# A transformer block on one core: the first 23 row maxima shared by ACT and DVE, the rotation summed out of PSUM, the normalisation in other blocks, and parts and rows in another order

## The chip, the cores and the metric

The kernel runs on one core of a Trainium2 chip. The engines are PE (matrix products), DVE and ACT and POOL (element by element), and SP, which here only starts transfers (DMAs); ACT can start them too. The metric is the time of one execution on the device in microseconds. An execution is told by the time from its first to its last instruction (its span) and by its own time, which lies a little above.

## The reference

The program computes one block: a layer norm with modulation, attention with rotary positions, a second layer norm, and a mixture of 16 experts of which 4 are weighted per token. Two sequences of 1024 tokens, 128 channels, 16 heads of 8.

```python
mod = (_silu(L0_c) @ L0_wmod).reshape(L0_c.shape[0], 6, 1, -1)
sa, ca, ga, sb, cb, gb = (mod[:, 0], mod[:, 1], mod[:, 2], mod[:, 3], mod[:, 4], mod[:, 5])
ga = (2 * (ga >= 0) - 1) * jnp.maximum(jnp.abs(ga), 0.25)
gb = (2 * (gb >= 0) - 1) * jnp.maximum(jnp.abs(gb), 0.25)
h = _layernorm(x, axis=-1) * (1 + ca) + sa
# attention of h
q = (x @ Wq.T + bq).reshape(B, T, H, D)      # k, v alike
q = apply_rope(q)                            # [x1*cos - x2*sin, x1*sin + x2*cos]; k alike
scores = jnp.einsum('bthd,bshd->bhts', q, k) / np.sqrt(D).astype(x.dtype)
attn = jax.nn.softmax(scores, axis=-1)
out = jnp.einsum('bhts,bshd->bthd', attn, v).reshape(B, T, C)
return out @ Wo.T + bo
# then
x = x + ga * attention
h = _layernorm(x, axis=-1) * (1 + cb) + sb
x = x + gb * _L0_ffn_ref(h, ...)             # router, top 4 of 16, two layers an expert with gelu
```

## The kernel before

Each engine has its own program in one order, written by hand; semaphores (`wait_ge`, `then_inc`) tie them together. The order in which instructions stand on an engine is the order in which they run.

**Blocks.** The 2048 tokens are four blocks of 512 (`TB`), two a sequence. Attention runs in 16 steps (`NSTEP`): a step is one block of queries by one group of four heads.

**Prologue.** DVE takes the statistics of the tokens and normalises the first sequence (`statistics`, `normalise`), POOL takes the power for the deviation, ACT normalises the second (`normalise_late`). PE turns the blocks (`transpose_x`), ACT modulates them (`modulate_h`), PE projects queries and keys (`project`), each once as it is and once with the halves of a head swapped. DVE makes the rotation from both (`rope`: two products into `rope_a` and `rope_b`, and their sum `roped`). So that bfloat16 products give the precision of float32, each of the eight results, k = 0 to 7, is cut into three bfloat16 parts: ACT copies the high part (`first_parts`), POOL subtracts (`take_rest`), ACT copies the middle (`middle_parts`), POOL subtracts again (`low_parts`). SP stores the parts as rows in DRAM (`store_keys`, `store_queries`; a part stands in up to three of six rows), and loads them back in the layout of a step (`stage`: `Qs` and `Ks`, 48 rows of partitions at 0 and again at 64, one half of the keys each). The second sequence's rows are stored from ACT's queue, nine DMAs (`store_rows`).

**The fill.** Softmax needs each query's maximum before the exponential. For 128 queries of one head (a tile, 16 a step) `max_tile` computes 1024 scores into two banks of PSUM, in two matmuls that take partitions 0 to 47 and 64 to 111 of the array side by side, and `maxima` reduces them on DVE. Step 0 cannot begin without its 16 maxima, and each step takes the later maxima of the step behind it (`SKEW` = 7 of the one after). So 16 + 7 = 23 maxima stand before the loop; I call that stretch the fill. `keep_busy` are matmuls whose result nobody reads. With the 16th maximum POOL splits the negated maxima (`split_shift`), DVE turns them (`turn_shift`), SP stores and loads them as two further rows of `Qs` (`bring_shift`).

**The loop.** `pe_step` sends 32 scores (`score`), 16 maxima tiles and the products with the values in a fixed pattern (`TILES_AT`, `PRODUCTS_AT`); ACT takes the exponentials (`act_step`), DVE the maxima (`dve_step`). Behind it come the output projection, the router and the experts, which the change leaves alone.

## Time and profile before

| | us |
|---|---|
| median of 3 runs | 566.71 |
| lowest, highest | 566.54, 569.1 |
| the profiled execution | 566.08 |
| its span | 564.3 |

The profile is of one execution. Its page gives the busy time of each engine and its share of the span; the timeline lists instructions in order of time, merged where they are alike (xN); a row begins with its start and its length. Mean granted clock of PE over the span: 0.993 of full speed.

### The profile page before, as it was taken

To read this page: it belongs to the slowest core of one execution; us is meant where nothing else is said; L and a number is where in the kernel's file an instruction comes from. 1 tells how busy PE (TensorE), PEld (TensorE's weight loads), DVE (VectorE), ACT (ScalarE), POOL (GpSimd) and SP (SyncE) were. 2 spreads that over 40 slices of the span, in tenths; PEclk is the share of its full clock that TensorE was granted. 3 is DMA by queue.
4 is the path that set the end of the run, shared out by engine and by line. 5 is a ranking of instruction groups with operands and counts; after the bars stand their busy time and mean duration, and the time that the engine had idled before them with its cause. 6 is when DMAs were issued, how large, how long until landed. Compare 5 with 4: busy or idle time off the path is not lost.

```text
span 564.3 us, 11567 instructions
## 1 busy us (share of the span) xinstructions
PE 538.7 (95%) x4155; PEld 267.6 (47%) x4155; DVE 525.8 (93%) x757; ACT 467.8 (83%) x827; POOL 163.5 (29%) x210
## 2 busy tenths in 40 slices
PE   4869999999999999999999999899999999999997
PEld 3436522222222222222222224467887788778885
DVE  8989999999999999999999996589899999989996
ACT  2641499999999999999999996777887899979996
POOL 2676105422446244224422445000070010000000
PEclk9979999999999999999999999999999999999999
DMA  6279431453244324532442253033631359522332
GB/s 213 50 188 313 99 91 29 113 114 89 44 98 115 92 42 97 114 93 43 96 116 89 49 164 118 2 118 113 197 96 56 120 150 307 151 77 93 100 88 76
DMA packets 53426, 62.28 MB, mean 110 GB/s; under 512 B 7388, under 2 KB 35340, under 8 KB 53368
## 3 DMA queue, kind: packets, MB, share of 16 engines
q1 hardware_dynamic: 50920, 58.39, 38.8%
q10 hardware_dynamic: 2448, 3.15, 1.5%
q8 instruction: 33, 0.54, 0.4%
q14 instruction: 25, 0.20, 0.1%
HBM read 45.20 MB, written 16.25 MB: 109 GB/s over the span
## 4 chain that ended last, share of the span: by engine, by line
PE 76%; DVE 12%; ACT 6%; issue 2%; POOL 1%; DMA 1%; SPq 0%; DVEq 0%; ACTq 0%; POOLq 0%
PE bank_o L1446 25%; PE bank_e L1428 14%; PE bank_m L1418 10%; DVE g_sb L1310 5%; PE bank_m L1622 3%; PE bank_m L1624 3%; PE bank_m L1623 3%; ACT g_hi L991 3%; DVE g_lo L1318 3%; PE bank_e L1635 3%; PE bank_e L1632 3%; PE bank_e L1633 2%; PE bank_e L1513 2%; PE bank_o L1455 2%; ACT oT L914 1%
## 5 line engine op out<-in xcount | busy, mean ns | idle before, releaser
L1113 DVE TENSOR_REDUCE neg_max<-bank_m 128x1 f32<-128x1024 f32 x256 | 295.3, 1218 | 6.3 <-PE bank_m L1418 3.1
L907 ACT ACTIVATE prob<-bank_e 128x512 f32<-128x512 f32 x480 | 259.6, 598 | 34.0 <-PE bank_e L1428 28.3
L1446 PE MATMUL bank_o<-prob,Vs 128*32 128x256 f32 (+1 forms) x1968 | 158.1, 399 | 0.9
L1418 PE MATMUL bank_m<-Ks,Qs 48*128 48x512 bf16 x512 | 127.2, 385 | 5.6 <-DMA Ks<-k_rows 3.9
L1428 PE MATMUL bank_e<-Qs,Ks 50*128 50x512 bf16 x480 | 125.7, 384 | 0.3 <-ACT prob L907 0.3
L991 ACT CAST g_hi<-g_sb 128x512 fp32r<-128x512 f32 x128 | 78.5, 625 | 19.7 <-DVE g_sb L1310 15.4
L1318 DVE TENSOR_TENSOR g_lo<-g_sb,g_hi 128x512 fp32r<-128x512 f32 x128 | 83.2, 691 | 6.3 <-ACT g_hi L991 1.3
L977 ACT ACTIVATE g_sb<-bank_m,bias 128x512 f32<-128x512 f32 x128 | 84.3, 687 | 3.8 <-PE bank_m L1624 3.8
L1446 PEld LDWEIGHTS bank_o<-prob,Vs 128*32 128x32 f32 x1968 | 40.8, 108 | 96.8 <-ACT prob L907 81.9
L1310 DVE TENSOR_TENSOR g_sb<-g_sb,cb 128x512 f32<-128x512 f32 x124 | 80.6, 691 | 5.3 <-ACT g_sb L977 4.1
L1428 PEld LDWEIGHTS bank_e<-Qs,Ks 50*128 50x128 bf16 x480 | 26.9, 93 | 99.3 <-ACT prob L907 97.1
L1622 PE MATMUL bank_m<-h_hi,w_hi 128*128 128x512 f32 x128 | 51.0, 398 | 0.0
L1624 PE MATMUL bank_m<-h_hi,w_lo 128*128 128x512 f32 x128 | 49.9, 390 | 0.0
L1623 PE MATMUL bank_m<-h_lo,w_hi 128*128 128x512 f32 x128 | 49.9, 390 | 0.0
L741 POOL TENSOR_TENSOR Vs<-v_all,bv_sb 128x256 f32<-128x256 f32 x16 | 11.6, 725 | 130.1 <-PE bank_o L1446 130.0
L759 POOL TENSOR_TENSOR rden_p<-sums_sb,neg_one 128x16 f32<-128x16 f32 x14 | 40.8, 2914 | 2.4 <-ACT sums_sb L920 2.4
L1632 PE MATMUL bank_e<-g_hi,w_hi 128*128 128x512 f32 x96 | 38.1, 397 | 1.0 <-ACT g_hi L991 1.0
L1635 PE MATMUL bank_e<-g_lo,w_hi 128*128 128x512 f32 x96 | 38.0, 395 | 0.0
L1633 PE MATMUL bank_e<-g_hi,w_lo 128*128 128x512 f32 x96 | 37.4, 390 | 0.0
L1418 PEld LDWEIGHTS bank_m<-Ks,Qs 48*128 48x128 bf16 x512 | 26.3, 95 | 9.4 <-issue 7.0
L1622 PEld LDWEIGHTS bank_m<-h_hi,w_hi 128*128 128x128 f32 x128 | 24.0, 188 | 7.0 <-issue 2.0
L1624 PEld LDWEIGHTS bank_m<-h_hi,w_lo 128*128 128x128 f32 x128 | 24.0, 188 | 5.1
(183 smaller groups left out, 516.4 us busy)
## 6 DMA issues: line engine op xcount, KB each, us to landing
cb<-comb_rows SPq DMA_DIRECT2D x62, 256.0 KB, 3.3
Qs<-q_rows SPq DMA_DIRECT2D x32, 192.0 KB, 3.9
Ks<-k_rows SPq DMA_DIRECT2D x31, 192.0 KB, 4.5
raw_w<-in_w SPq DMA_DIRECT2D x32, 128.0 KB, 2.7
high_rows<-high_w SPq DMA_DIRECT2D x16, 256.0 KB, 2.0
low_rows<-low_w SPq DMA_DIRECT2D x16, 256.0 KB, 2.7
w_hi<-high_rows SPq DMA_DIRECT2D x16, 256.0 KB, 4.2
w_lo<-low_rows SPq DMA_DIRECT2D x16, 256.0 KB, 4.8
```

The lines of the kernel that those rows point to most:

```text
L907: act.activation(prob[:, at:at + wide, :], bank_e[:, bank * TB:(bank + wide) * TB].rearrange("p (a t) -> p a t", t=TB), ACT.Exp, scale=flo ...
L977: act.activation(g_sb[:, q, c, :], bank_m[q][:, c * TB:(c + 1) * TB], ACT.Gelu, bias=bias[p][:, c:c + 1]).then_inc(gelu_ok, 1)
L991: act.copy(g_hi[:, q, c, :], g_sb[:, q, c, :]).then_inc(ghi_ok, 1)
L1113: dve.tensor_reduce(neg_max[q][:, r:r + 1], bank_m[r % 2][:, :], AX.X, ALU.max, negate=True).then_inc(max_ok, 1)
L1310: dve.tensor_tensor(g_sb[:, q, c, :], g_sb[:, q, c, :], weights, ALU.mult).then_inc(gc_ok, 1)
L1318: dve.tensor_tensor(g_lo[:, q, c, :], g_sb[:, q, c, :], g_hi[:, q, c, :].bitcast(F32), ALU.subtract).then_inc(glo_ok, 1)
L1418: mm = pe.matmul(bank_m[r % 2][:, half * TB:(half + 1) * TB], Qs[q][rows, hh, t * P:(t + 1) * P], Ks[q][rows, hh, :], start=True, stop=True)
L1428: pe.matmul(bank_e[:, bank * TB:(bank + 1) * TB], Ks[p][rows, hh, at * P:(at + 1) * P], Qs[p][rows, hh, :], start=True, stop=True).then_in ...
L1446: mm = pe.matmul(bank_o[hh * VW:(hh + 1) * VW, cols], Vs[p][:, half * (KT // 2) + at, hh, :], prob[:, (phase * UNITS + u) % RING, cols], s ...
L1622: pe.matmul(bank, w_hi[p][:, 0, chunk], h2_hi[:, cols], start=True, stop=False)
L1623: pe.matmul(bank, w_hi[p][:, 0, chunk], h2_lo[:, cols], start=False, stop=False)
L1624: pe.matmul(bank, w_lo[p][:, 0, chunk], h2_hi[:, cols], start=False, stop=True).then_inc(h_mm, 1)
```

## The change

Four things are changed, all ahead of the main loop.

1. *The first 23 maxima.* PE computes the scores with the first half of the keys (A, 512 columns, 48 rows) and, in one matmul of 112 rows, the second half minus the first (B - A): the new tile `diff_k` holds the negated first half at rows 0 to 47, zeros to 63 and the second half from 64. ACT writes relu(B - A) to SBUF (`take_over`), DVE adds A and takes the maximum, negated (`tensor_tensor_reduce`). Three pairs of banks and three buffers (`over`) go round instead of two. ACT negates step 0's keys (`negate_first`), POOL two heads of step 1's (`negate_next`).
2. *The rotation.* The first product stays in PSUM, in the projection's own bank; the sum reads it there. `project` waits for the sum where it waited for the product.
3. *The normalisation* goes in groups of 4, 4 and 8 tiles; only two of the six modulation vectors are computed first, the others behind projection 0, copied by ACT (`other_modulation`).
4. *Order.* Parts are cut in another order; the second sequence's rows are stored from SP's queue, keys in two halves (12 DMAs); two value projections and six `keep_busy` stand ahead of the fill, one `keep_busy` a tile in it; the gates are made by POOL in step 2; constants are loaded later.

On DVE, at the seam of rotation and fill, before (`neg_max` are the maxima, negated; a number behind a name is its buffer):

```order
L1084 SCALAR_TENSOR_TENSOR rope_a<-bank_m1,bqk_sb,cos_sb 128x512
L1087 SCALAR_TENSOR_TENSOR rope_b<-bank_m1,bqk_sb,sin_sb 128x512
L1094 TENSOR_TENSOR roped<-rope_a,rope_b 128x512
L1108 COPY raw_a<-bank_e 128x256
L1113 TENSOR_REDUCE neg_max0<-bank_m0 128x1
L1113 TENSOR_REDUCE neg_max0<-bank_m1 128x1
```

and the same place now:

```order
L1196 SCALAR_TENSOR_TENSOR bank_m1<-bank_m1,bqk_sb,cos_sb 128x512
L1199 SCALAR_TENSOR_TENSOR rope_b<-bank_m1,bqk_sb,sin_sb 128x512
L1206 TENSOR_TENSOR roped<-bank_m1,rope_b 128x512
L1227 ISA over0,neg_max0<-bank_m1,over0 128x512
L1227 ISA neg_max0 128x1
L1227 ISA over1,neg_max0<-bank_e,over1 128x512
L1227 ISA neg_max0 128x1
L1227 ISA over2,neg_max0<-bank_m0,over2 128x512
```

The copy is gone from DVE, one instruction a maximum became two, and three banks go round.

On SP, from the last stores of the first sequence's keys to the shift of step 0 (`shift_rows`), before:

```order
L397 DMA k_rows<-k_part 96x1024
L417 DMA Qs<-q_rows 48x4x512
L425 DMA Ks<-k_rows 48x4x512
L417 DMA Qs<-q_rows 48x4x512
L425 DMA Ks<-k_rows 48x4x512
L404 DMA q_rows<-q_part 384x1x512
L404 DMA q_rows<-q_part 128x2x512
L404 DMA q_rows<-q_part 128x512
L588 DMA wo_sb<-in_woT 128x128
```

and now, from the same stores, up to the end of the staging of step 1:

```order
L424 DMA k_rows<-k_part 96x1024
L424 DMA k_rows<-k_part 128x3x512
L431 DMA q_rows<-q_part 384x1x512
L424 DMA k_rows<-k_part 128x2x512
L431 DMA q_rows<-q_part 128x2x512
L424 DMA k_rows<-k_part 128x512
L431 DMA q_rows<-q_part 128x512
L437 DMA Qs<-q_rows 48x4x512
L445 DMA Ks<-k_rows 48x4x512
L437 DMA Qs<-q_rows 48x4x512
L445 DMA Ks<-k_rows 48x4x512
L613 DMA diff_k<-k_rows 48x2x512
```

Six stores stand ahead of the staging that were on ACT's queue; six more, and a pair of weight loads, stand behind it and ahead of the shift.

On ACT, ahead of the fill and in its first tiles, now (`over` is the relu of the difference):

```order
L945 ACTIVATE diff_k<-Ks 48x512 x2
L914 CAST q_part<-rest 128x512
L908 CAST q_part<-roped 128x512
L952 ACTIVATE over<-bank_m 128x512
L914 CAST k_part<-rest 128x512
L952 ACTIVATE over<-bank_e 128x512
L927 COPY v_all<-bank_o 128x512
L952 ACTIVATE over<-bank_m 128x512
L914 CAST q_part<-rest 128x512
```

where it had, in the same stretch, only its parts, the values and then the nine stores:

```order
L839 CAST q_part<-roped 128x512
L845 CAST q_part<-rest 128x512
L858 COPY v_all<-bank_e 128x512
L858 COPY v_all<-bank_o 128x512
L858 COPY v_all<-bank_e 128x512
L397 DMA k_rows<-k_part 128x3x1024
```

The evictions now alternate with the last parts and the values. The core of the diff:

```diff
-                    dve.scalar_tensor_tensor(out=rope_a[:, w, :], in0=bank_m[i][:, 0:TB], scalar=bqk_sb[:, 2 * w:2 * w + 1],
+                    dve.scalar_tensor_tensor(out=bank_m[i][:, 0:TB], in0=bank_m[i][:, 0:TB], scalar=bqk_sb[:, 2 * w:2 * w + 1],
...
-                    dve.tensor_tensor(roped[:, n % 2, w, :], rope_a[:, w, :], rope_b[:, w, :], ALU.add).then_inc(rope_sum, 1)
+                    dve.tensor_tensor(roped[:, n % 2, w, :], bank_m[i][:, 0:TB], rope_b[:, w, :], ALU.add).then_inc(rope_sum, 1)
...
             def maxima(m, q, r):
+                g = m * MAXU + r
+                if g < NFILL:
+                    dve.wait_ge(max_mm, g + 1)
+                    dve.wait_ge(max_over, g + 1)
+                    dve.tensor_tensor_reduce(out=over[g % NOVER][:, :], in0=fill_pair[g % 3][:, 0:TB], in1=over[g % NOVER][:, :], scale=-1.0,
+                                             scalar=3.0e38, op0=ALU.add, op1=ALU.min,
+                                             accum_out=neg_max[q][:, r:r + 1]).then_inc(max_ok, 1)
...
             def max_tile(m, q, r, halves=(0, 1)):
+                if g < NFILL:
+                    wait(pe, max_ok, g - 2)
+                    pair = fill_pair[g % 3]
+                    pe.wait_ge(diff_ok, m * HG + hh + 1)
+                    pe.matmul(pair[:, TB:2 * TB], Qs[q][0:HALF + ROWS, hh, t * P:(t + 1) * P],
+                              diff_k[m][0:HALF + ROWS, hh, :], start=True, stop=True).then_inc(diff_mm, 1)
+                    pe.matmul(pair[:, 0:TB], Qs[q][0:ROWS, hh, t * P:(t + 1) * P], Ks[q][0:ROWS, hh, :],
+                              start=True, stop=True).then_inc(max_mm, 1)
+                    return
...
+            def take_over(g):
+                act.wait_ge(diff_mm, g + 1)
+                wait(act, max_ok, g - NOVER + 1)
+                act.activation(over[g % NOVER][:, :], fill_pair[g % 3][:, TB:2 * TB], ACT.Relu).then_inc(max_over, 1)
...
-                        wait(pe, rope_half, 4 * (n - 1) + 2 * i + j + 1)
+                        if j == 0:
+                            wait(pe, rope_sum, 2 * (n - 1) + i + 1)
+                        else:
+                            wait(pe, rope_half, 4 * (n - 1) + 2 * i + 2)
...
             pool.wait_ge(v_ok, 2)
-            for m in range(NBUF - 1):
-                stage_v(0, m, m)
-            gates()
+            pool.wait_ge(vones_ok, NBUF)
+            stage_v(0, 0, 0)
+            pool.wait_ge(staged[1], 64)
+            pool.wait_ge(diff_ok, HG)
+            pool.wait_ge(v_staged, 1)
+            for hh in range(HG // 2):
+                negate_next(hh)
+            pool.wait_ge(diff_ok, HG + HG // 2)
+            stage_v(0, 1, 1)
             split_shift(0)
             for m in range(NSTEP):
+                if m == 2:
+                    gates()
...
-            pe.wait_ge(rope_half, 4 * NBLK)
-            pe.wait_ge(staged[0], 48)
+            project_v(0)
+            project_v(1)
+            pe.wait_ge(mod_ok, 1)
+            keep_busy(6, bank_s[0])
+            pe.wait_ge(rope_sum, 2 * NBLK)
+            pe.wait_ge(raw_ok, 1)
+            pe.wait_ge(mod_rest, 1)
+            pe.wait_ge(staged[0], 32)
+            pe.wait_ge(first_low, 16)
             for r in range(MAXU):
                 if r % BT == 0:
                     pe.wait_ge(first_heads[r // BT], 16)
                 max_tile(0, 0, r)
-                if r in (2, 4, 6, 8):
-                    project_v(r // 2 - 1)
+                if r in (4, 6):
+                    project_v(r // 2)
                 elif r > 8:
-                    keep_busy(3, bank_s[0])
+                    if r == 9:
+                        pe.wait_ge(v_ok, NBLK)
+                    keep_busy(1, bank_o)
             pe.wait_ge(staged[1], 64)
+            pe.wait_ge(diff_in, 16)
             for r in range(SKEW):
                 max_tile(1, 1, r)
-                keep_busy(3, bank_s[0])
-            pe.wait_ge(in_consts, 16 * N_CONST)
+                keep_busy(1, bank_o)
+            pe.wait_ge(max_ok, NFILL)
+            pe.wait_ge(first_other, 16)
             pe_step(0, first=True)
```

## Rows read from the trace of the kernel before

**Rows 1.** the page, busy time of the engines: us (share), instructions

```profile
PE 538.7 (95%) x4155; PEld 267.6 (47%) x4155; DVE 525.8 (93%) x757; ACT 467.8 (83%) x827; POOL 163.5 (29%) x210
```

**Rows 2.** windows: us, PE, PEld, DVE, ACT, POOL busy, PEclk, DMA, GB/s

```profile
30.00:34.60 4.60, 0.77 (x5) 0.41 (x3) 4.47 (x6) 2.04 (x4) 4.60 (x4) 0.97 0.71 178
...
34.60:40.00 5.40, 4.38 (x18) 2.21 (x18) 3.63 (x4) 1.54 (x4) 2.85 (x3) 0.50 0.79 234
...
50.00:56.00 6.00, 6.00 (x43) 4.27 (x42) 6.00 (x7) 0.00 (x0) 2.21 (x9) 1.00 1.08 386
...
76.00:95.00 19.00, 18.77 (x202) 5.12 (x204) 18.74 (x20) 18.07 (x35) 7.06 (x9) 1.00 0.38 85
```

**Rows 3.** timeline, from the first 16 maxima to the first scores

```profile
54.92 0.22 POOL L750 TENSOR_TENSOR shift_parts<-neg_max,ones_w 128x16 bf16<-128x16 f32 x1 [3.38 <-DVE neg_max L1113]
...
55.94 0.20 DVE L1119 STREAM_TRANSPOSE shift_T<-shift_parts 128x32 bf16<-128x32 bf16 x1
...
56.17 0.61 SPq L446 DMA_DIRECT2D shift_rows<-shift_T  x1
...
58.19 0.55 SPq L450 DMA_DIRECT2D Qs<-shift_rows  x2
...
62.67 0.39 PE L1428 MATMUL bank_e<-Qs,Ks 50*128 50x512 bf16 x1
```

**Rows 4.** the first 23 maxima (line L1113, 34 to 64 us)

```profile
L1113 DVE TENSOR_REDUCE neg_max<-bank_m x23: 1183/1224/1226, 35.3 to 61.9; 128x1 f32<-128x1024 f32 x23
```

**Rows 5.** timeline, one tile of the fill on PE, then ACT on scores

```profile
49.62 0.39 PE L1418 MATMUL bank_m<-Ks,Qs 48*128 48x512 bf16 x2
...
49.94 0.94 PE L1513 MATMUL bank_e<-xn,id_f 128*128 128x128 f32 x6
...
67.81 2.78 ACT L907 ACTIVATE prob<-bank_e 128x512 f32<-128x512 f32 x5 [0.50 <-PE bank_e L1428]
```

**Rows 6.** timeline at the first maximum: start us, us, engine, line, what

```profile
30.16 0.61 PE L1410 MATMUL bank_e<-wmod_sb,silu_w 128*128 128x128 f32 x4
...
34.13 0.41 DVE L1108 COPY raw_a<-bank_e 128x256 f32<-128x256 f32 x1
...
34.64 1.04 PE L1418 MATMUL bank_m<-Ks,Qs 48*128 48x512 bf16 x4 [3.87 <-DMA Ks<-k_rows]
...
35.29 1.23 DVE L1113 TENSOR_REDUCE neg_max<-bank_m 128x1 f32<-128x1024 f32 x1 [0.74 <-PE bank_m L1418]
```

**Rows 7.** timeline, PE before the fill: modulation, three projections

```profile
7.91 2.69 PE L1369 MATMUL bank_e<-silu_c,wmod_sb 128*128 128x2 f32 x12 [7.91 <-DVE silu_c L1060]
...
12.58 7.72 PE L1386 MATMUL bank_m<-hT,wqk_sb 128*128 128x512 f32 x16
...
21.61 3.70 PE L1386 MATMUL bank_m<-hT,wqk_sb 128*128 128x512 f32 x8 [0.87 <-ACT hT L832]
```

**Rows 8.** the rotation's operations by line: L1084, L1094

```profile
L1084 DVE SCALAR_TENSOR_TENSOR rope_a<-bank_m,bqk_sb,cos_sb x8: 737/740/751, 14.4 to 31.5; 128x512 f32<-128x512 f32 x8
...
L1094 DVE TENSOR_TENSOR roped<-rope_a,rope_b x8: 692/1080/1691, 16.0 to 32.9; 128x512 f32<-128x512 f32 x8
```

**Rows 9.** timeline, row stores on the ACT and SP queues, a staging load

```profile
46.25 0.42 ACTq L397 DMA_DIRECT2D k_rows<-k_part  x1
...
53.44 1.36 ACTq L404 DMA_DIRECT2D q_rows<-q_part  x2
...
34.33 2.49 SPq L397 DMA_DIRECT2D k_rows<-k_part  x3
...
42.37 0.45 SPq L425 DMA_DIRECT2D Ks<-k_rows  x1
```

**Rows 10.** DMA issues, 0 to 80 us: KB each, us to landing

```profile
q_rows<-q_part ACTq DMA_DIRECT2D x2, 384.0 KB, 6.5
...
Ks<-k_rows SPq DMA_DIRECT2D x5, 192.0 KB, 4.1
```

**Rows 11.** timeline, a tensor_scalar of POOL

```profile
48.47 0.86 POOL L733 TENSOR_SCALAR mag<-mag 128x256 f32<-128x256 f32 x1
```

More of the change, by code:

```diff
@@ L582, in _ @@
                 store_keys(sp, 0, others, part, slice(0, T), rows_out)
+            every = slice(0, H * D)
+            sp.wait_ge(part_lo, 2 * NBLK - 2)
+            for part in range(3):
+                store_keys(sp, 1, every, part, low_keys, rows_late)
+                store_queries(sp, 2, every, part, rows_late)
             sp.wait_ge(rows_out, 16 * 6)
             stage(sp, 1, 1)
[L585 removed]
+            sp.dma_start(diff_k[1][HALF:HALF + ROWS, :, :],
+                         k_rows[0, HG * D:HG * D + HG // 2 * D, :, TB:T].rearrange("(h d) e t -> (d e) h t", h=HG // 2)).then_inc(diff_in, 16)
+            sp.dma_start(Ks[0][HALF:HALF + ROWS, :, :],
+                         k_rows[0, first, :, high_keys].rearrange("(h d) e t -> (d e) h t", h=HG)).then_inc(first_other, 16)
             for part in range(3):
[L587 removed]
+                store_queries(sp, 1, every, part, rows_out)
+            sp.wait_ge(part_lo, 2 * NBLK)
+            for part in range(3):
+                store_keys(sp, 1, every, part, high_keys, rows_late)
+                store_queries(sp, 3, every, part, rows_late)
+            load_raw(sp, 0)
+            bring_shift(sp, 0, 0)
+            stage(sp, 2, 2)
             sp.dma_start(wo_sb[:, :], woT).then_inc(in_consts, 16)
@@ L711, in _ @@
             take_rest(1)
-            for k in range(2, 2 * NBLK):
+            take_rest(2)
+            low_parts(1)
+            low_parts(2)
+            take_rest(3)
+            for k in range(4, 2 * NBLK):
                 take_rest(k)
@@ L874, in _ @@
             first_parts(3)
+            first_parts(4)
             middle_parts(3)
-            for k in range(2 * B, 2 * NBLK):
-                first_parts(k)
-                middle_parts(k)
-                if k == 2 * NBLK - 2:
-                    values(0)
-            for n in range(1, NBLK):
-                values(n)
-            act.wait_ge(part_hi, 4 * B)
-            act.wait_ge(part_mid, 4 * B)
-            act.wait_ge(part_lo, 4 * B)
-            store_rows(act, 1, slice(0, H * D), rows_late)
+            negate_first(0)
+            first_parts(5)
+            negate_first(1)
+            middle_parts(4)
+            first_parts(6)
+            negate_first(2)
+            negate_first(3)
+            middle_parts(5)
+            first_parts(7)
+            take_over(0)
+            middle_parts(6)
+            take_over(1)
+            values(0)
+            take_over(2)
+            middle_parts(7)
+            take_over(3)
+            values(1)
+            take_over(4)
+            take_over(5)
+            take_over(6)
+            values(2)
+            take_over(7)
+            take_over(8)
+            values(3)
+            for g in range(9, NFILL):
+                take_over(g)
             for k in range(3):
@@ L1367, in _ @@
             pe.wait_ge(silu_step, 3)
-            for j in range(6):
+            for j in range(2):
                 mm = pe.matmul(bank_s[0][:, j * B:(j + 1) * B], wmod_sb[:, j, :], silu_c[:, :], start=True, stop=True)
@@ L1401, in _ @@
             project(0)
+            for j in range(2, 6):
+                pe.matmul(bank_s[1][:, B * C + (j - 2) * B:B * C + (j - 1) * B], wmod_sb[:, j, :], silu_c[:, :], start=True, stop=True)
+            pe.wait_ge(silu_wide, B)
+            for b in range(B):
+                mm = pe.matmul(bank_s[1][:, b * C:(b + 1) * C], silu_w[:, b, :], wmod_sb[:, 2, :], start=True, stop=True)
+            mm.then_inc(mod_mm, 1)
             project(1)
@@ L1406, in _ @@
             project(3)
-            pe.wait_ge(mod_ok, 1)
-            pe.wait_ge(silu_wide, B)
-            for b in range(B):
-                mm = pe.matmul(bank_s[1][:, b * C:(b + 1) * C], silu_w[:, b, :], wmod_sb[:, 2, :], start=True, stop=True)
-            mm.then_inc(mod_mm, 1)
             def max_tile(m, q, r, halves=(0, 1)):
                 hh, t = r // BT, r % BT
-                wait(pe, max_ok, m * MAXU + r - 1)
+                g = m * MAXU + r
+                if g < NFILL:
[7 more added lines that the diff above has]
+                    return
+                wait(pe, max_ok, g - 1)
                 for half in halves:
```

188 lines of the change are left out of this document (114 added, 74 removed).

## The prediction

> **What bounds the kernel now.** I began with the page's busy line [rows 1]: PE 95% and DVE 93% of a span of 564.3 us, so over the whole neither has room, and a change can only pay where another engine is idle. The windows [rows 2] show where that is. The steady attention stage (76 to 95 us) keeps PE, DVE and ACT at 18.8, 18.7 and 18.1 of 19 us; nothing in the diff reaches it. The stretch from 34.6 to 62.7 us, which I call the fill, is different: ACT is busy 1.54 of 5.4 us at its start and 0.00 of 6 us between 50 and 56, while DVE and PE stand at 6.00 of 6. In the fill the kernel takes the first 23 row maxima; the first scores of the main loop start behind it, at 62.67 [rows 3]. Each maximum is one TENSOR_REDUCE over 1024 columns of 1.22 us (the line's rows give ns as min/median/max), started from 35.3 to 61.9, thus one per 26.6/22 = 1.21 us [rows 4]. PE goes at the same pace, but half by choice: a tile is 0.32 us of matmuls (49.62 to 49.94) and 0.94 us of warming matmuls that feed nothing [rows 5]. So DVE bounds the fill and PE is filled up to it. Everything behind 62.67 depends on that moment alone: what the change is worth is how far the first score moves.
>
> **Start of the fill.** Before, PE ends its last prologue work at 30.77, then idles 3.87 us until the keys land, and starts at 34.64; DVE's rotation ends about 34.2 and a 0.41 us copy follows it; the first maximum is at 35.29 [rows 6]. In the change PE's chain in front is: the two first of six modulation matmuls, the transposes, projection 0, the other four modulation matmuls and the two wide ones, projections 1 to 3, then value projections 0 and 1 and six warming matmuls. The four cost 8 of 12 pieces of 2.69 us = 1.8 us, the two wide ones 0.61 [rows 6, 7]. They leave the place before projection 0 (12.58) or behind projection 3 and come back between 0 and 1: PE reaches the end of projection 3, now 30.2, at 30.2 - 1.8 + 1.8 + 0.6 = 30.8. Normalising four tiles ahead of the rest can start it up to 1.5 us sooner, and the rotation, whose sum is now written in the same bank so that the next projection waits for it rather than for its first half, can cost as much; I count both at nothing. The projections themselves stay as they are, 3.70 us each with the clock up [rows 7]. Then come 2 x 8 pieces at 0.61/4 = 0.15, 2.4 us, and 12 pieces at 0.94/6 = 0.16, 1.9 us: PE is free at 35.1 (bounds 33 and 36.5). These pieces cover the old idle gap, so the clock, granted at 0.50 in the 5.4 us behind that gap and at 1.00 in the full windows later [rows 2], should stay at its higher level, 2.4 GHz.
>
> DVE is not what this start waits for. The rotation's own sum took 692 to 1691 ns, median 1080, where the operations that read PSUM took 737 to 751 [rows 8]; with one input in PSUM it should take 0.7. The Trainium skill, "SBUF — State Buffer", section "SBUF: two separate sides", says that a DVE operation with two SBUF inputs and a GpSimd operation that reads SBUF hold a shared port in turn, each for a whole instruction. By that rule the spread is GpSimd's, and eight sums save 8 x (1.08 - 0.69) = 3.1 us of DVE; by the rows alone it lies between 0 and that. Either way DVE ends before 35.1, so the sum does not use it.
>
> **The pace of a tile.** The change takes max(A, B) as A + relu(B - A): PE computes A and, over 112 rows, B - A; ACT evicts relu of the difference; DVE adds and reduces 512 columns. On DVE a 512-column operation that reads PSUM takes 0.74 [rows 8]; the order shows a second instruction behind each, the accumulator's read, which the trace does not have: between nothing and the 0.20 of the small transpose [rows 3]. Its first instruction is also new here, bounded by 0.74 and by the 1.22 of the reduction [rows 4]. I take 0.74 + 0.06 = 0.80, at the lower end, since it reads half the columns. PE: two matmuls that can no longer run side by side, 0.16 (half a pair) to 0.39 each [rows 5], taken at 0.22, and one warming matmul of 0.31: 0.75. ACT: five evictions of 512 columns in 2.78 us, so (2.78 - 0.60)/4 = 0.55 [rows 5]. Three buffers turn in PE 0.39 + ACT 0.60 + DVE 0.80 + about 0.5 of hand-overs = 2.3, 0.77 a tile. All near 0.8, against 1.21.
>
> The Trainium skill, "ScalarE: Activation LUTs", section "Rules for kernel authors", says to do relu and max on VectorE, not ScalarE. Followed here it puts the relu on DVE: 0.74 + 0.80 = 1.54 a tile, 23 x 0.33 = 7.6 us worse than before. The window with ACT at 0.00 of 6 us speaks against it, and ACT's 0.55 stays under DVE's 0.80.
>
> But ACT has other work first: behind takeover 0 to 8 stand two middle parts and four value copies, 15 operations x 0.55 = 8.3 us. First DVE operation: 35.1 + 0.4 + 0.6 + 0.3 = 36.4; tile 8 starts at 44.3; tile 15 ends at 44.3 + 7 x 0.8 + 0.8 = 50.7, where it was 54.9 (POOL's release, [rows 3]): 4.2 us sooner.
>
> **What is late next.** From tile 15 the shift of step 0 is split by POOL, turned by DVE, stored by SP and loaded back: before, 54.92, 55.94, 56.17, 58.19, and landed about 2.0 later, 60.2, so 5.3 us, all hidden under the last seven maxima [rows 3]. Now three queues stand in that path.
> SP: nine stores of rows leave ACT's queue, where they took from 46.25 to 54.80, 0.95 us each [rows 9], and, the keys halved, become twelve on SP, six ahead of step 1's staging and six behind. SP's staging ended at 42.8 [rows 9]; SP is free of the keys' stores at 36.8 [rows 9]; six more at 0.8 to 0.95 and the four loads at 0.45 to 0.6 end near 44.5 and lands 4.1 later [rows 10], 48.6. Behind it are two new loads, nine stores and two weight loads, 10 us: SP reaches the shift's store at 54.5 (bounds 53 and 56.5).
> POOL: two negations of step 1's keys wait for that landing. 256 columns took 0.86 [rows 11], so 512 take 1.7 (bounds 0.9 and 2.2): 50.3 and 52.0. Tile 16 waits for the first and is just on time. Behind the second, POOL stages values and splits: 53.3; DVE turns at 53.6, its six last tiles wait behind that turn, and end at 53.6 + 6 x 0.8 = 58.4.
> DMA: the queues ran at 386 GB/s, share 1.08, between 50 and 56 [rows 2]; a store then took 6.5 us to land [rows 10]. The same bytes now pass from 36 on, so it is fuller early and no worse at the shift: I give its two legs the 4.0 us of before. Shift landed 58.5.
> The first score starts when both are there, 58.5 instead of 62.67: 4.2 us. The gates' ten operations move to POOL's step 2, where POOL is busy 7 of 19 us [rows 2]; if that cover were gone they would cost about 6 us. The constants' loads move behind step 2's staging and their waits to the end of the loop: nothing. ACT's row waits go to place 18 of step 0: nothing.
>
> **The sum.** 564.3 - 4.2 = 560.1 span; the profiled execution was 566.08, 1.8 outside its span, so 561.9; the runs' median was 566.71, 0.6 above it: 562.5, against which I state the time. A measurement of this kernel can tell about 0.5%, 2.8 us: faster is below 563.9.
>
> **The rivals.**
> *All queues are kinder* (0.22): small stores issue faster, POOL's negations cost 0.9, PE starts the fill at 33.5. Then tile 15 ends at 49, the fill at 55.5 to 56: 7 us, 559.5. For it: the bounds; against: three estimates must err alike.
> *The shift is late* (0.20): SP reaches it at 56.5 and each of its two legs waits 1 us more behind stores in full DMA queues: 62.5 lands, or the new DVE pair takes 1.0 and the fill ends there. 0 to 2 us gained, 565.6. For it: share 1.08 and 6.5 us to land; against: bytes come earlier.
> *The clock falls in the fill: slower* (0.08). Before, 3.87 us of idle PE were followed by a granted 0.50. In the fill's first nine tiles PE now has 0.44 us of matmuls in 0.9. At 1.2 GHz a tile costs PE 2 x 0.75 = 1.5 us, and it decides as soon as PE's tile is above 1.21, that is below a mean of 0.62. At 0.50 throughout, 36.4 + 23 x 1.5 = 71: 8 us late, 575; for half of the tiles 571. Against: value projections and warming matmuls fill the gaps.
> *It does not do what it says* (0.05): a wait serialises PE, ACT and DVE, 2.3 us less overlap makes 1.2 a tile: 566.7.
> *The forecast* (0.45): 562.5, own range 560 to 564.5.
>
> The range of 8 in 10: 557.5 to 568. Faster: most of 0.45 and all of 0.22, 0.65; within 0.5%: 0.26; slower: 0.09.
>
> **What would show it.** The first score near 58.5; first maximum near 36.4; DVE's new pair near 0.80 a tile behind tile 9; the clock at 1.00 from 31 to 58; tile 16 held by POOL's negation; the last wait before the first score either the last maximum or the shift's load; from there on all rows 4.2 us earlier with equal length. Wrong would be: a clock below 1 in the fill, a pace above 1 us, SP issuing its shift store after 57, or any stage after the first score that changes its length.

## The result and the profile after

The changed kernel took 578.47 us (median of 4 runs, 572.95 to 582.81) against 567.30 of the kernel before beside it (4 runs, 566.54 to 569.1): a ratio of 1.016, interval 1.0082 to 1.0237. I had forecast 562.5. The profiled execution took 578.89 with a span of 577.1, 12.8 more than before. Here and in all experiments the medians hold every run, while the ratios leave out runs more than 1.5% above the fastest of their kernel, so the two need not agree.

From the page of the changed kernel, busy time by engine (us, share, instructions) and the clock that PE was granted in each fortieth of the span, in tenths of 2.4 GHz:

```profile
PE 551.2 (96%) x4111; PEld 265.6 (46%) x4111; DVE 515.2 (89%) x778; ACT 483.1 (84%) x857; POOL 172.6 (30%) x218
...
PEclk9999559999999999999999999999999999999999
```

DVE lost 10.6 us of work and ACT gained 15.3 [rows 1], as the change meant. PE gained 12.5 us with 44 instructions fewer: its instructions were longer. The two fives, slices 5 and 6 (58 to 87 us), say why. Where the 12.8 us arose is seen at the marks between the stages: DVE's turn of the shifts at each step. First before, steps 1 and 2:

```profile
75.96 0.20 DVE L1119 STREAM_TRANSPOSE shift_T<-shift_parts 128x32 bf16<-128x32 bf16 x1
...
94.67 0.20 DVE L1119 STREAM_TRANSPOSE shift_T<-shift_parts 128x32 bf16<-128x32 bf16 x1
```

and the same in the changed kernel (start, length, then engine, line and what), with the first score:

```profile
67.14 0.60 PE L1566 MATMUL bank_e<-Qs,Ks 50*128 50x512 bf16 x1 [0.27 <-DVE neg_max L1227]
...
88.84 0.20 DVE L1238 STREAM_TRANSPOSE shift_T<-shift_parts 128x32 bf16<-128x32 bf16 x1
...
107.72 0.20 DVE L1238 STREAM_TRANSPOSE shift_T<-shift_parts 128x32 bf16<-128x32 bf16 x1
```

The first score came at 67.14 instead of 62.67 [rows 3], 4.5 us late. The turn of step 1 came 12.9 late, that of step 2 13.1 late, and nothing was added behind it. So 4.5 us went ahead of the first score and 8.4 in step 0. The windows (span of the window, its length, busy PE, PEld, DVE, ACT, POOL, the granted clock, DMA share, GB/s) show both:

```profile
49.00:53.80 4.80, 4.80 (x22) 2.07 (x21) 3.59 (x12) 3.01 (x6) 0.00 (x0) 1.00 1.12 167
53.80:56.50 2.70, 1.08 (x6) 0.45 (x6) 0.71 (x4) 0.56 (x2) 2.51 (x2) 1.00 1.10 321
56.50:67.00 10.50, 10.36 (x26) 3.83 (x25) 4.94 (x15) 3.74 (x7) 4.91 (x9) 0.51 0.81 233
67.00:86.00 19.00, 18.86 (x89) 6.28 (x93) 10.01 (x11) 9.73 (x19) 0.00 (x0) 0.50 0.15 19
```

To 56 us the clock is 1.00. PE idles 1.62 us from 54.0 on, and from 56.6 to 87 it is granted 0.50, 1.2 GHz. A window of 19 us of the main loop holds 18.7 us of DVE's work in the steady state [rows 2]; in the one from 67 to 86 us it holds 10.0. The first stage of the loop runs at half speed behind PE.

The fill itself, row by row. First the prologue, POOL's zeroings and the DVE instructions beside them:

```profile
8.61 1.82 POOL L734 MEMSET diff_k<- 32x2048 bf16 x1
10.38 1.88 POOL L735 MEMSET Qs<- 32x2048 bf16 x1
12.21 1.09 POOL L736 MEMSET diff_k<- 32x1024 bf16 x1
...
7.84 2.67 DVE L1164 TENSOR_SCALAR xn<-x_sb,mv,rstd 128x128 f32<-128x128 f32 x4
9.09 1.42 DVE L1178 COPY mod<-bank_e 128x4 f32<-128x4 f32 x1
10.65 2.80 DVE L1164 TENSOR_SCALAR xn<-x_sb,mv,rstd 128x128 f32<-128x128 f32 x4
...
13.51 1.12 PE L1496 MATMUL bank_e<-id_f,xn 128*128 128x128 f32 x4 [1.76 <-DVE xn L1164]
...
26.56 3.70 PE L1510 MATMUL bank_m<-hT,wqk_sb 128*128 128x512 f32 x8 [1.00 <-ACT hT L901]
```

Eight normalised tiles took 5.5 us; PE waited for them, and the third projection began at 26.56 instead of 21.61 [rows 7], 4.95 late. Not all of that is the normalisation. Projection 0 began at 14.41, 1.8 later than before, and took 5.94 us for its eight matmuls where a later projection takes 3.70: its weight loads start 0.85 us apart, the later ones 0.43, though the row of the granted clock reads 1.00 there. In e2, below, which is the same program up to there, projection 0 took 4.69 us and the third began at 25.38, so 1.2 us of it differ from one execution to the next. Then a tile of the fill on PE, and DVE's and ACT's groups in the fill (busy us, mean ns | idle before and releaser):

```profile
49.09 0.38 PE L1548 MATMUL bank_m<-diff_k,Qs 112*128 112x512 bf16 x1
49.41 0.39 PE L1550 MATMUL bank_m<-Ks,Qs 48*128 48x512 bf16 x1
49.72 0.49 PE L1651 MATMUL bank_o<-xn,id_f 128*128 128x128 f32 x2
50.05 0.38 PE L1548 MATMUL bank_m<-diff_k,Qs 112*128 112x512 bf16 x1
...
L1227 DVE CUSTOM_DVE_ANT_0 over<-bank_m,over 128x512 f32<-128x512 f32 x15 | 10.3, 691 | 7.2 <-ACT over L952 7.2
L952 ACT ACTIVATE over<-bank_m 128x512 f32<-128x512 f32 x15 | 9.0, 602 | 6.0 <-PE bank_m L1548 5.9
```

A tile starts every 0.96 us: three starts 0.32 apart on PE. DVE needs 0.69 and waits for ACT, ACT 0.60 and waits for PE. Last, the end of the fill, POOL's two negations, tile 16, and the shift on SP:

```profile
53.99 2.98 POOL L796 TENSOR_SCALAR diff_k<-Ks 48x512 bf16<-48x512 bf16 x2 [9.29 <-DMA Ks<-k_rows]
...
55.65 0.38 PE L1548 MATMUL bank_e<-diff_k,Qs 112*128 112x512 bf16 x1 [1.62 <-POOL diff_k L796]
...
58.28 0.21 DVE L1238 STREAM_TRANSPOSE shift_T<-shift_parts 128x32 bf16<-128x32 bf16 x1 [0.78 <-POOL shift_parts L813]
...
58.52 0.60 SPq L466 DMA_DIRECT2D shift_rows<-shift_T  x1
...
62.30 0.56 SPq L470 DMA_DIRECT2D Qs<-shift_rows  x2
```

### The profile page after: what moved, and what is told of

Same layout as the page of the kernel before. It is cut to its first block, busy times and chain, and to the rows that moved or that the text cites. A ratio compares the mean times of both kernels' runs of the same rounds, so it can differ in the third digit from the quotient of the medians.

```text
span 577.1 us, 11612 instructions
## 1 busy us (share of the span) xinstructions
PE 551.2 (96%) x4111; PEld 265.6 (46%) x4111; DVE 515.2 (89%) x778; ACT 483.1 (84%) x857; POOL 172.6 (30%) x218
## 4 chain that ended last, share of the span: by engine, by line
PE 75%; DVE 11%; ACT 6%; issue 2%; POOL 2%; DMA 2%; SPq 1%; POOLq 0%; ACTq 0%; DVEq 0%
PE bank_o L1584 25%; PE bank_e L1566 14%; PE bank_m L1556 9%; DVE g_sb L1430 5%; PE bank_m L1771 3%; PE bank_m L1773 3%; PE bank_m L1772 3%; ACT g_hi L1105 3%; DVE g_lo L1438 3%; PE bank_e L1784 3%; PE bank_e L1781 2%; PE bank_e L1782 2%; PE bank_o L1593 2%; PE bank_o L1651 1%; ACT oT L1028 1%
## 5 line engine op out<-in xcount | busy, mean ns | idle before, releaser
L1232 DVE TENSOR_REDUCE neg_max<-bank_m 128x1 f32<-128x1024 f32 x233 | 269.2, 1216 | 12.9 <-PE bank_m L1556 9.7
L1584 PE MATMUL bank_o<-prob,Vs 128*32 128x256 f32 (+1 forms) x1968 | 160.3, 404 | 0.8
L1566 PE MATMUL bank_e<-Qs,Ks 50*128 50x512 bf16 x480 | 129.1, 394 | 0.3 <-DVE neg_max L1227 0.3
L1556 PE MATMUL bank_m<-Ks,Qs 48*128 48x512 bf16 x466 | 121.0, 390 | 0.0
L1772 PEld LDWEIGHTS bank_m<-h_lo,w_hi 128*128 128x128 f32 x128 | 24.1, 188 | 4.7
```

Source lines behind the costliest of these rows:

```text
L1232: dve.tensor_reduce(neg_max[q][:, r:r + 1], bank_m[r % 2][:, :], AX.X, ALU.max, negate=True).then_inc(max_ok, 1)
L1556: mm = pe.matmul(bank_m[r % 2][:, half * TB:(half + 1) * TB], Qs[q][rows, hh, t * P:(t + 1) * P], Ks[q][rows, hh, :], start=True, stop=True)
L1566: pe.matmul(bank_e[:, bank * TB:(bank + 1) * TB], Ks[p][rows, hh, at * P:(at + 1) * P], Qs[p][rows, hh, :], start=True, stop=True).then_in ...
L1584: mm = pe.matmul(bank_o[hh * VW:(hh + 1) * VW, cols], Vs[p][:, half * (KT // 2) + at, hh, :], prob[:, (phase * UNITS + u) % RING, cols], s ...
L1772: pe.matmul(bank, w_hi[p][:, 0, chunk], h2_lo[:, cols], start=False, stop=False)
```

## The experiments

Fifteen kernels ran, each beside the kernel before on the same chip; the ratios are to it. In the diffs `...` marks what is left out. Each trace is of one execution.

### Is it the zeroings? (e1, e3)

e1, the changed kernel with them early and as 32-bit words:

```diff
+            for tile in (Qs[0], diff_k[0], Qs[1], diff_k[1]):
+                pool.memset(tile[HALF // 2:HALF, :, :].rearrange("p h t -> p (h t)").bitcast(F32), 0.0)...
             pool.memset(Vs[1][:, :, :, :], 0.0).then_inc(zeroed, 1)
...
-            pool.memset(diff_k[0][HALF // 2:HALF, :, :], 0.0).then_inc(diff_zero, 1)
```

> The changed kernel with one edit: POOL's four zeroings of Qs and diff_k are made as float32 words (half the elements) right after its constants, and none stands between the first deviations. Theory M (these zeroings held DVE's normalisation, xn 0.34 to 1.9 us each): the third projection goes from 26.6 back to about 22, the first maximum from 40.0 to 35.5, the first score from 67.1 to about 62.5. POOL's negation of step 1's keys moves with it, so PE's idle 1.6 us ahead of tile 16 stays and the clock still falls: 578.5 - 4.7 = 574. Rival (the prologue is late for PE's order alone: modulation and turning of block 1 ahead of projection 0): third projection stays at 25 or later, 577 to 578.

Measured: 573.63 us (572.20 to 581.47, 5 runs), ratio 1.0101 (1.0073 to 1.0128). The medians differ by 4.8 us, but the two kernels' intervals overlap, so the times alone do not show the gain. The trace does: PE reaches the fill 3.3 us sooner, at 35.51 instead of 38.78.

```profile
35.51 0.38 PE L1543 MATMUL bank_m<-diff_k,Qs 112*128 112x512 bf16 x1 [0.51 <-DMA diff_k<-k_rows]
```

The traced execution took 581.03; in it the clock fell to 0.50 at 39 us already, in the first tiles, so it tells nothing about the wait before tile 16.

e3, the kernel before with three such zeroings of buffers behind its first deviation:

```diff
                 pool.tensor_tensor(rstd[:, r], veps[:, r], neg_half[:, r], ALU.pow)...
+                if b == 0:
+                    pool.memset(Qs[0][HALF // 2:HALF, :, :], 0.0)...   # and two more
```

> The kernel before with three zeroings added on POOL behind the first deviation (the sizes of the changed kernel: 32 partitions by 2048, 2048 and 1024 bfloat16), nothing else. Theory M: DVE's eight normalisations, 0.34 us each, are held behind them, first projection 3 to 4 us later, and all behind it: 567 + 3 to 4 = 570.5. Rival (no lock: the zeroings run beside DVE): xn stays at 0.34 and only the second deviation is late, 567 within 1 us.

Measured: 571.44 us, ratio 1.0073 (1.0048 to 1.0098), 4.7 us more than before. Its timeline, POOL and DVE at the same moment:

```profile
9.18 1.80 POOL L693 MEMSET Qs<- 32x2048 bf16 x1
...
9.15 5.40 DVE L1057 TENSOR_SCALAR xn<-x_sb,mv,rstd 128x128 f32<-128x128 f32 x8 [0.84 <-POOL rstd L690]
```

and the same eight instructions in the kernel before:

```profile
9.12 2.14 DVE L1049 TENSOR_SCALAR xn<-x_sb,mv,rstd 128x128 f32<-128x128 f32 x8 [0.84 <-POOL rstd L688]
```

So the zeroings on POOL hold DVE's normalisation. SP's wait for them aside, nothing else was added to this kernel, so they cost it 4.7 us. The normalisation is 3.3 of them. Another 1.0 is in projections 0 and 1, which took 8.71 us instead of 7.72 [rows 7], the slow start again. The Trainium skill, "SBUF — State Buffer", section "SBUF: two separate sides", says that a DVE operation in a mode that uses two ports and a GpSimd operation hold a shared port pair in turn, each for the whole instruction. The row agrees: 5.40 us where 2.14 were enough. The prediction used that section for the rotation's sums against GpSimd's reads and did not apply it to the memsets that the change adds.

### Is it the idle time before tile 16? (e2, e10)

e2, the changed kernel with five warming matmuls in that gap:

```diff
+            keep_busy(5, bank_o)
             pe.wait_ge(staged[1], 64)
```

> The changed kernel with five more warming matmuls (10 pieces, 1.6 us) ahead of PE's wait for step 1's keys. Theory I (the clock falls because PE stood idle 1.6 us ahead of tile 16): the clock stays at 1.00, tiles 16 to 22 cost 0.95 instead of 1.69 each, the first score is at about 62.5 and step 0 takes 18.8 instead of 21.7 plus its low stretch: 8 to 12 us less, 566 to 570. Rival T (it falls because a tile's PE work is thinner than before, one warming matmul instead of three, or because of the sum of small gaps): the clock falls all the same, within 2 us of 578.

Measured: 578.71 us (574.08 to 585.21, 4 runs), ratio 1.0204 (1.0137 to 1.0272), no gain. In its trace (574.08) tile 16 follows without a gap and the last seven tiles keep 0.96 us; the clock then fell behind the next wait, which the slow tiles had covered. It had also been low for a while in the first tiles, the first line below, where the changed kernel with the same instructions had kept 1.00:

```profile
40.00:43.00 3.00, 2.67 (x9) 1.59 (x9) 2.15 (x7) 2.57 (x6) 2.59 (x6) 0.59 0.98 315
...
63.68 0.37 PE L1566 MATMUL bank_e<-Qs,Ks 50*128 50x512 bf16 x1 [1.48 <-DMA Qs<-shift_rows]
...
63.00:70.00 7.00, 6.32 (x25) 3.01 (x25) 2.45 (x2) 3.26 (x6) 1.03 (x2) 0.60 0.82 141
70.00:80.00 10.00, 10.00 (x53) 2.54 (x56) 6.32 (x6) 5.47 (x11) 0.00 (x0) 0.50 0.00 0
```

e10, e1 with the loads of step 1 ahead of the six late stores:

```diff
-            sp.wait_ge(part_lo, 2 * NBLK - 2)
-            for part in range(3):
-                store_keys(sp, 1, every, part, low_keys, rows_late)
-                store_queries(sp, 2, every, part, rows_late)
             sp.wait_ge(rows_out, 16 * 6)
             stage(sp, 1, 1)
...
+            sp.wait_ge(part_lo, 2 * NBLK - 2)   # and the six stores
```

> e1 (zeroings early; one warmer a tile) with SP's loads of step 1 and of tile 16's second operand moved ahead of the six late row stores. It takes the wait before tile 16 away (1.6 us in the changed kernel, and some 3 us of stores lie ahead of the loads on SP). Theory T (thin work lowers the clock, the wait before tile 16 does not): the loads land some 3 us earlier, T(0) comes 1.5 us earlier, and the clock falls all the same in the last tiles or in step 0: 571 to 574 us, at most 2 us better than e1 (573.6). Rival I (the idle stretch lowers it): the clock stays and the time is 564 to 566 us. A third outcome, that the late stores now hold the shift or the stage of step 2 back, would show as a wait on a DMA at the first score.

Measured: 571.91 us median of 10, from 564.66 to 581.85; ratio 1.0035 (0.9998 to 1.0072). Against the changed kernel POOL's negations came 7.2 us earlier (46.80 for 53.99; e1's earlier prologue is in this), DVE's turn of the first shift at 52.72 for 58.28, tile 16 did not wait. But PE then idled in front of the first score, and was granted 0.56 behind it (in this trace too the clock had been low in the first tiles, 0.50 from 38 to 40 us):

```profile
60.56 0.37 PE L1560 MATMUL bank_e<-Qs,Ks 50*128 50x512 bf16 x1 [2.77 <-DMA Qs<-shift_rows]
...
60.00:70.00 10.00, 9.44 (x36) 4.44 (x37) 4.12 (x4) 4.73 (x9) 1.21 (x2) 0.56 0.63 98
```

The wait was only moved. The time fell where the theory of thin work had put it (571 to 574), but the trace shows a wait. The earliness that I had forecast for the shift was there, and did not help.

### Is it thin work? (e4, e6, e7, e9)

e4, the kernel before with one warming matmul a tile in place of three:

```diff
-                    keep_busy(3, bank_s[0])
+                    keep_busy(1, bank_s[0])
```

> The kernel before with one warming matmul a tile in the fill instead of three. Theory I (only a stretch without any PE work lowers the clock): PE's tile is 0.32 + 0.31 beside DVE's 1.16, no longer stretch idle than 0.5 us, the clock stays as before and the time is 566 to 567 (DVE's 1.16 for PE's 1.19 a tile is 0.6 us). Rival T (thin work lowers it): the clock stays at or falls to 0.5 in the fill and the main loop's first steps, 572 to 580.

Measured: 573.11 us, ratio 1.0117 (1.0081 to 1.0153). The reduction on DVE still sets the pace, so PE stops for 0.2 to 0.4 us in each tile; behind five such gaps, from 49.7 to 54.2 us, the clock falls and stays down for more than 25 us:

```profile
50.93 0.39 PE L1418 MATMUL bank_m<-Ks,Qs 48*128 48x512 bf16 x2 [0.41 <-DVE neg_max L1113]
...
46.00:52.00 6.00, 4.63 (x28) 2.73 (x28) 6.00 (x7) 0.59 (x1) 5.49 (x9) 1.00 0.99 282
...
54.30:80.00 25.70, 25.70 (x101) 10.41 (x101) 18.73 (x17) 8.09 (x15) 3.75 (x7) 0.50 0.42 107
```

I first read this as "thin work lowers the clock". It shows less: here the work was thin and had gaps. e6 and e7 are e1 with two and three warming matmuls a tile behind tile 9, e9 is e6 with one more in each of the first nine tiles:

```diff
-                keep_busy(1, bank_o)
+                keep_busy(2, bank_o)      # e6, e9; 3 in e7
...
+                    if g < 9:             # e9, between the tile's two matmuls
+                        keep_busy(1, pair)
```

> The kernel with early float32 zeroings (e1) and two warming matmuls a tile behind tile 9 instead of one. At the full clock PE's tile is 0.32 + 0.32 + 0.63 = 1.27, so the fill takes as long as before and the first score comes at about 62. Theory T: more warming work keeps the clock up or brings it back before step 0: 566 to 568. Rival R (the fill's matmuls of few rows keep it low whatever one adds): clock 0.50 through the fill and most of step 0, 574 to 582.

> As e6 with three warming matmuls a tile, as many as the kernel before had. PE's tile is 0.64 + 0.94 = 1.58 at the full clock: 23 tiles end at 35 + 9 + 22 = 66, first score 66. Theory T: the clock is at 1.00 by then and step 0 takes its 18.8: 570. Rival R: 575 and more.

> e6 (the zeroings of POOL early and as words, two warmers a tile behind tile 9 and in tiles 16 to 22) with one more warmer in each of the first nine tiles, between the two matmuls of the tile, into the bank that the second matmul then overwrites. In e6 the granted clock was 0.53 in 38 to 42 us and 0.62 in 42 to 46, behind tiles that PE does in 0.64 us with no warmer. If thin work is what lowers it (theory T): the clock stays at 1.00 there; two tiles and two value products at the low clock took 2.0 us longer than they need, nine warmers cost 9 x 0.32 = 2.9 us of PE where PE is the bound and nothing where ACT is: between 1 us faster and 1 us slower than e6, 563.5 to 566.5 us, and the clock row shows no half level. Rival: the clock falls for another reason (the values' products, the idle time before the fill) and falls all the same: 567 to 569 us, since the warmers then run at half clock.

Measured: e6 565.67 (563.96 to 571.99 in 10 runs), ratio 0.9988 (0.9952 to 1.0024); e7 573.51, ratio 1.0112 (1.0077 to 1.0146); e9 565.71 (565.09 to 566.71 in 12 runs), ratio 0.9969 (0.9956 to 0.9982). With two the tile costs 1.18 us instead of 0.96 and yet the time is 6 us (by the ratios) to 8 us (by the medians) better than e1's. With three PE needs 1.40 a tile and the gain is eaten. e6's clock still fell in the first nine tiles in its profiled run, e9's nowhere. First e6, then e9:

```profile
38.00:42.00 4.00, 4.00 (x13) 2.10 (x12) 2.17 (x7) 2.44 (x5) 2.50 (x6) 0.53 0.99 330
```

```profile
40.00:45.00 5.00, 5.00 (x30) 3.30 (x28) 2.80 (x8) 2.98 (x6) 0.73 (x1) 1.00 0.97 324
...
PEclk9999999999999999999999999999999999999999
```

The runs' clocks of e9 lie between 0.996 and 1.000, and its spread shrank from 8 us to 1.6.

### Everything but the shared maxima (e5, e8)

e5 is the changed kernel with its reductions as before (`NFILL = 0`, three warming matmuls, no take-over, negation or zeroing); e8 the kernel before with the rotation summed out of PSUM:

```diff
-    dve.tensor_tensor(roped[:, n % 2, w, :], rope_a[:, w, :], rope_b[:, w, :], ALU.add)
+    dve.tensor_tensor(roped[:, n % 2, w, :], bank_m[i][:, 0:TB], rope_b[:, w, :], ALU.add)   # e8
```

> The changed kernel without its first part: the 23 maxima go over 1024 columns on DVE as before, with three warming matmuls a tile, no take-overs, no negations, and no zeroings of Qs and diff_k; rotation, normalisation and order of parts and rows stay changed. Theory T (PE's thin and slower tile lowers the clock, and the zeroings hold the prologue): neither is here, the clock is back at 1.00 within 7 us of the fill's start, the first score at 60 to 63, time 563 to 567. Rival S (the stores moved to SP's queue make step 1's keys late): tile 16 waits for them, as in the changed kernel, first score at 65 or later, 569 and more.

> The kernel before with the rotation's first product left in PSUM and summed from there, and the projections waiting for the sum. The eight sums drop from 0.69 to 1.69 us to 0.69 each (3 us of DVE), the projections wait up to 0.4 longer each. The fill starts when the keys land, behind POOL's and ACT's parts, which lose nothing: 0 to 1.5 us less, 565.3 to 567. Rival (the projections' later wait reaches the fill): 568.

Measured: e5 566.82, ratio 0.9997 (0.9974 to 1.0021); e8 566.43, ratio 0.9993 (0.9973 to 1.0013). Parts 2 to 4 of the change, without the zeroings, are worth nothing that these runs could tell from zero, within 1.5 us. e5's traced execution (570.76, its slowest) had its first score at 67.51, not at 60 to 63, with the clock at 0.50 from 47 to 56 us behind waits of 0.65 to 1.10 us in its early tiles. The rotation's sums did become shorter, all eight of them, against 692/1080/1691 ns before [rows 8]:

```profile
L1094 DVE TENSOR_TENSOR roped<-bank_m,rope_b x8: 691/691/693, 16.4 to 32.4; 128x512 f32<-128x512 f32 x8
```

### What the change is worth once PE never waits (e11, e12, e13, e14, e15)

e11 is e9 with e10's order of loads. e12 is e11 with one warming matmul a tile, as in the changed kernel, and PE filled in front of step 0:

```diff
+            keep_busy(7, bank_o)
             pe.wait_ge(max_ok, NFILL)
...
-            load_raw(sp, 0)
             bring_shift(sp, 0, 0)
+            load_raw(sp, 0)
```

> e9 with SP's loads of step 1 ahead of the late row stores as in e10. In e6 PE did not wait for these loads, so theory T expects the time of e9 within 0.7 us, unless e9's faster first tiles bring tile 16 ahead of the landing; then up to 1.5 us better than e9. The rival, that SP's order decides the pace of the end of the fill, expects 2 us or more better than e9.

> e11 (zeroings early, a warmer in each of the first nine tiles, step 1 staged ahead of the late row stores) with one warmer a tile instead of two behind tile 9 and in tiles 16 to 22, seven warmers on PE ahead of step 0's first wait to fill the idle time in front of the first score, and the raw expert weights of expert 0 loaded behind the shift rows instead of ahead of them. Tiles 9 to 22 then start 0.96 apart instead of 1.18, 14 x 0.22 = 3.1 us earlier at T(0). If idle time is what lowers the clock (rival I, for which e10 left room: there the clock held at 1.00 through thirteen tiles of this pace and fell behind an idle 2.8 us), nothing idles here: clock 1.00 throughout, first score about 60.0 behind the shift load instead of 62.4, 561.5 to 564 us. If thin work alone does it (theory T), the clock falls somewhere in the fill or in step 0 all the same in most runs: 568 to 576 us, and runs spread over several us.

Measured: e11 565.49, ratio 0.9968 (0.9955 to 0.998), as e9. e12 564.12 (563.14 to 570.23, 12 runs), ratio 0.995 (0.9927 to 0.9974), clock 0.998 or more in 11 of 12 runs: faster than the kernel before by 2.5 us and, by the medians, than the changed kernel by 14.4. Its tiles behind tile 9 are those of the changed kernel, 0.96 us with one warming matmul, so in those tiles thin work alone is not what lowers the clock. e13 is e12 without the seven fillers, e14 without the warming matmuls of the first nine tiles, e15 with the zeroings late again.

> e12 without the seven warmers ahead of step 0's first wait: PE then idles about 3 us (1.00 + 2.05) in front of the first score, at 58 to 61 us, and nothing else changes. Theory G (the clock falls behind stretches in which PE idles, long or many): the clock falls about 60 us in most runs and stays at 0.50 well into step 0, as in e10; 568 to 574 us. Rival F (what counts is the first nine tiles; once they are dense the clock holds): 564 us as e12.

> e12 without the warmers in the first nine tiles; the fillers ahead of step 0 stay. PE then has idle stretches of 0.3 to 0.5 us before tile 0 and at tile 4 as in e6, and the tiles behind it are thin. Theory G: the clock falls at 37 to 45 us in a part of the runs and comes back, and it doesn't fall before step 0; 563 to 568 us, spread over more than e12. Rival F: it falls in the first tiles and again later; 568 us or more.

> e12 with POOL's four zeroings back where the changed kernel has them (behind the first two deviations, in bf16). If their price is a delay of the prologue that stands by itself, as e3 and e1 say, it comes on top of e12 at a clock that holds: 564.1 + 4.7 = 568.8 us (568 to 570). Rival: with the fill no longer bound by what the prologue hands over, part of it is hidden: below 567 us; or the delay opens idle time that lowers the clock: 572 us or more.

Measured: e13 569.48 (563.75 to 571.72, 12 runs), ratio 1.0028 (0.9999 to 1.0058); e14 569.78 (564.05 to 578.28, 12 runs), ratio 0.9971 (0.9944 to 0.9997) without its five slowest; e15 567.06 (566.63 to 568.21), ratio 0.9998 (0.9982 to 1.0014). e13 did what theory G said. e14 missed: five of its twelve runs took 575.9 to 578.3, with a mean clock of 0.967 to 0.970. e15 fell between its two forecasts: of the 4.7 us for the zeroings 2.9 came back. The first score, and the window behind it, in e12:

```profile
61.13 0.37 PE L1569 MATMUL bank_e<-Qs,Ks 50*128 50x512 bf16 x1 [1.00 <-DMA Qs<-shift_rows]
...
61.00:64.00 3.00, 2.87 (x18) 1.46 (x18) 1.28 (x2) 2.00 (x4) 1.23 (x2) 1.00 0.95 217
```

in e13:

```profile
60.45 0.37 PE L1569 MATMUL bank_e<-Qs,Ks 50*128 50x512 bf16 x1 [2.03 <-DMA Qs<-shift_rows]
...
61.00:64.00 3.00, 3.00 (x16) 1.53 (x16) 1.23 (x1) 1.62 (x3) 1.68 (x3) 0.55 1.07 207
```

and in e14:

```profile
60.12 0.37 PE L1567 MATMUL bank_e<-Qs,Ks 50*128 50x512 bf16 x1 [2.22 <-DMA Qs<-shift_rows]
...
61.00:64.00 3.00, 3.00 (x14) 1.34 (x13) 1.23 (x1) 1.36 (x4) 2.49 (x4) 0.50 1.09 215
```

e13's first score is 0.7 us earlier than e12's, and the kernel is 5.4 us slower by the medians, 4.4 by the ratios: the gap of 2.03 us is followed by 0.55. The single runs say the same: the mean clock was 0.989 or less in 9 of 12 runs of e13 and in 1 of 12 of e12. In e14 I had expected the fall in the first tiles; in the profiled run it did not come there but behind the 2.22 us in front of the first score, since faster first tiles made that gap longer. What the traces have in common is therefore PE's waits: those of 1.62 us in the changed kernel, 1.48 in e2, 2.77 in e10, 2.03 in e13 and 2.22 in e14, and the short ones in every tile of e4, were followed by 0.50; those of 1.00 in e12 and 0.57 in e9 and e11 were not. Only for the wait in front of the first score is this shown by an edit, e13 against e12; for the 1.62 us before tile 16 it is read from the trace, as e2 filled that wait and met the next one. The fall in the first nine tiles of e1, e2, e6, e7 and e10, behind waits of 0.3 to 0.5 us, is another matter: e14 and the changed kernel had the same instructions there and nearly the same waits (0.4 and 0.3) and kept the clock in their traces. So one and the same stretch of the program lost the clock in one execution and kept it in another, and what decides it stays open. Shown is only that the clock was steady in the kernels with a warming matmul in each of these tiles (e9, e11, e12, e13, e15); e14's five slow runs, of which there is no trace, may be such falls.

The Trainium skill, "TensorE: Matmul & The Clock Gate", section "Loop structure matters more than you think", says that a long wait for a DMA between matmuls makes the following ones run at the lower clock, while back-to-back ones keep the higher. The traces agree: in e13 PE waited 2.03 us for the shift's load and was granted 0.55 behind it; in e12, where the fillers left 1.00 us of that wait, the clock stayed at 1.00.

## Why the prediction was wrong

The forecast's span was 560.1 and the measured one 577.1, 17.0 us more. They stand at three marks: tile 16 began at 55.65 instead of 50.3, 5.35 late; from there to the first score it took 11.5 us instead of 8.2, 3.3 more; and step 0 took 8.4 more.

**The clock** was the step that failed most: the last two of these, 11.7 us. I wrote that value projections and warming matmuls cover the old gap, so the clock "should stay at its higher level". They did cover that one: the granted clock reads 1.00 up to 56 us. I then laid out the end of the fill with tile 16 "just on time" and never asked what PE does if it is not. It waited 1.62 us, and six of the seven tiles behind that wait took about 1.7 us each. The rival of a falling clock had 0.08 and a price of 571 to 575. It came, but not in the first nine tiles where I had looked for it, and its price missed the larger half, because I let the low clock end with the fill. It stayed 30 us, through step 0. e15, the changed kernel with warming matmuls in the first nine tiles, PE's wait in front of step 0 filled, and step 1 and the shift loaded earlier, takes 567.06: 11.4 us less by the medians, 9 by the ratios, go with these together.

**The prologue.** The zeroings on POOL were not in my sum at all. The fill's first matmul came at 38.78 instead of 35.1 and the first maximum at 39.95 instead of 36.4; with the zeroings out of the way (e1) it is 35.51, so the rest of that chain came out near my figure. In time they cost 4.7 us in the kernel before (e3) and 2.9 where the clock holds (e15 less e12).

**PE's pace.** DVE's pair was 0.69 + 0.08 = 0.77 (I had 0.80), ACT's eviction 0.60 (0.55), but PE's tile 0.96, not 0.75. I had taken the matmuls at 0.22 each; they start 0.32 apart, the 112-row one and the 48-row one alike. So PE was the bound, one tile at 0.96 where I had 0.80, and tile 15 ended at 54.77 instead of 50.7: 3.55 of the 4.1 us are the late start, the rest is the pace.

**The queues.** SP's staging of step 1 was over at 49.15 and landed at 53.99, not 48.6. The negations took 1.49 each (I had 1.7), but from 53.99 on, and stand ahead of the split of the shift, so that DVE turned it at 58.28 instead of 53.6. The forecast's own reason, that step 1 must be there in time, was right as a mechanism and 5.4 us off in size. SP was through its other work at 57.02, past my bound of 56.5, but did not hold the shift: it waited for that turn and stored at 58.52. The shift's first leg, given as 2.0, took 3.8 (58.52 to 62.30); under tiles of 1.69 us it was hidden. In e12 it took 4.2 (54.89 to 59.06), and the shift is the last wait (61.13).

**What held:** the rotation's sums at 0.69; every stage behind step 0 is unchanged, so the gates, the constants' loads and ACT's waits show no cost (DVE's turns are 18.9 and 18.8 us apart there, 18.7 and 18.8 before). With the clock held, the change with its own zeroings gains nothing (e15, ratio 0.9998), and with the zeroings early 2.5 us and not 4.2 (e12): its first score is at 61.13 where I had 58.5, 2.2 of that for the shift's first leg.

## What to carry over

When a change makes a stage that PE was padded through shorter, list every wait that PE will meet there, its length with the worst landing of its transfer, and price the low clock to the end of the next stage, not of the wait. Fill such a wait with dead matmuls before counting on the gain: here the fillers (e13 to e12) were worth 4.4 to 5.4 us and the whole idea, once mended, 2.5. And a zeroing on POOL is not free for a busy DVE: e1 put the zeroings first in POOL's program and as 32-bit words, and the fill began 3.3 us sooner.
